# Tridiagonalising a graph Laplacian column by column: ScalarE nudges the next vector, m1 is formed earlier, the corrections move ahead

## Chip, cores and metric

One Trainium2 chip, one core. The time is the device time of the whole program in microseconds (us), the median of several runs. The engines are TensorE (PE in the profile; its weight loads PEld), VectorE (DVE), ScalarE (ACT), GpSimd (POOL) and SyncE (SP).

## What is computed

A graph layer through the eigenvectors of a normalised Laplacian, then a gated layer of experts, each with a layer norm before it and a residual. The change is in the first step of the eigenvectors' computation alone.

```python
deg = jnp.sum(A, axis=0) + jnp.sum(A, axis=1) - jnp.diagonal(A)
L_norm = d_inv_sqrt[:, None] * (jnp.diag(deg) - A) * d_inv_sqrt[None, :]
_, U = jnp.linalg.eigh(L_norm)                  # 512 x 512
agg = jnp.einsum('mn,bnd->bmd', U.T, features)  # 16 x 512 x 128
out = relu(agg @ W1 + b1) @ W2 + b2
x = x + jnp.einsum('nm,bmd->bnd', U, out)
x = x + experts(layernorm(x))                   # 8 experts, hidden size 512
```

## The kernel before

The kernel finds the eigenvectors in stages: `tridiagonalise` (lines 207 to 594) reduces the 512 x 512 matrix to three diagonals with Householder reflections, later stages find the eigenvalues, the vectors of the tridiagonal matrix and their transformation back, and then come the graph layer and the experts. All operands of `tridiagonalise` stay on the chip, in f32.

Its loop runs over 511 columns k. A vector of 512 is kept as 128 partitions x 4 blocks; as k grows, the number W of blocks below the diagonal falls from 4 to 1 (`shape_of`, line 196). For W of 4 or 3 the row products are made in two parts, otherwise in one (`parts_of`, line 201). Columns are gathered in panels of 32. Within a panel the matrix A is not updated; instead the t earlier columns of the panel enter as 2t = n correction terms, whose coefficients z are formed with the stored vectors V and W of the panel (tile VW). At a panel's end A is updated (lines 287 and 489).

One column, with the lines of the profile. VectorE makes the new vector x (L574) and its square (L520). TensorE multiplies the rows of A by x (L327, 32 output partitions a block) and sums the norm over partitions (L315). Meanwhile `vectors_of` on VectorE finishes V and W of the column before: L479 (V), L482 (m1, from the old column sums y and a_col), L485 and L486 (W; it signals w_ready). ScalarE copies the rows (L402), takes the root (L389), writes the pivot row of W (L406) and copies the corrections (L410) that TensorE formed from W and x (L338). VectorE turns the root into the scalars (L528 to L533). TensorE spreads the corrections z over all partitions (L347) and turns the copied rows into a column, one product a block (L350, into pcol). VectorE multiplies V and W by z (L540) and sums over the terms (L544) to y and a_col; at W of 1 or 2 the tile C that it sums also holds the column from pcol, copied by ScalarE (L415), at 3 and 4 it is added afterwards (L550). Dots of x, y and the pivot entry (L560, ScalarE's L419, L562) are summed over partitions by TensorE (L355). VectorE forms rym (L564) and nudges its entry at the next pivot by a tiny constant (L568), reads the dots (L571), and the next x follows (L574) from rym and ScalarE's xtm (L423, L424).

The order on each engine is the order of the code; engines wait for each other by semaphores, and `Order.then` (line 24) makes an engine wait for its own instruction. TensorE fills its pauses with products of zeros (`keep_clock`, L282): 1024 columns after the norm at W of 1 or 2, 2048 after the L350s, 1536 after L355, 512 columns an instruction.

## Time and profile before

| | |
|---|---|
| runs | 5074.14 us median of 3 (5070.9 to 5097.83) |
| profiled execution | 5064.1 us, span 5062.3 us, mean granted clock 0.853 |
| VectorE busy | 3726.9 us (74%), 17126 instructions |
| TensorE busy | 3537.9 us (70%), 20204 products |
| ScalarE busy | 2507.2 us (50%) |

Busy shares are averages over stages with different limits, and a large part of TensorE's busy time is the products of zeros. In the rows below, a group gives the busy time and the mean of one instruction, then the idle time of its engine just before it and, behind the arrows, what ended it; the idle time also holds the short hand-over from one instruction to the next.

### The profile page before, as it was taken

The page shows a single profiled execution, that of the slowest core. Times are in us where ns is not written, and L with a number is a line of the kernel's source. Part 1 is how long each engine was busy: PE and PEld are TensorE (multiplying, and loading weights), DVE is VectorE, ACT ScalarE, POOL GpSimd, SP SyncE. Part 2 cuts the span into 40 slices and gives each one's busy share as a digit, 9 for nine tenths or more (in the row PEclk, how much of TensorE's full clock was granted, in tenths as well). Part 3 has the DMA queues.
Part 4 walks back from the last instruction along what each step waited for, and adds up shares of the span by engine and source line. Part 5 has one row for each costly group of instructions (what it writes and reads, how often), then busy time and mean ns, then how long its engine had stood idle before and what let it go on. Part 6 is the DMA issues. An engine that isn't in the chain of part 4 may idle for free. (4 is left out here: it accounts for less than half of the span.)

```text
span 5062.3 us, 79789 instructions
## 1 busy us (share of the span) xinstructions
PE 3537.9 (70%) x20204; PEld 1778.7 (35%) x20204; DVE 3726.9 (74%) x17126; ACT 2507.2 (50%) x9471; POOL 1451.3 (29%) x4927
## 2 busy tenths in 40 slices
PE   7899999889988888878877434323240004999999
PEld 4455454444443433333333211101130002445554
DVE  6777787777777777776777788888888895545444
ACT  4666566666666666665666564666630000122121
POOL 0777777777777777000000000000000000000000
PEclk9999899999989999998899766666675557999999
DMA  0000000000000000000000000000000002000000
GB/s 9 2 2 2 1 2 2 1 1 2 1 1 1 1 1 1 1 1 1 1 1 1 1 0 1 0 0 0 0 1 0 0 0 54 0 5 9 7 7 9
DMA packets 17669, 16.81 MB, mean 3 GB/s; under 512 B 1880, under 2 KB 14560, under 8 KB 17248
## 3 DMA queue, kind: packets, MB, share of 16 engines
q1 hardware_dynamic: 17248, 12.02, 0.9%
q8 instruction: 163, 2.67, 0.2%
q14 instruction: 258, 2.11, 0.1%
HBM read 7.83 MB, written 4.19 MB: 2 GB/s over the span
## 5 line engine op out<-in xcount | busy, mean ns | idle before, releaser
L282 PE MATMUL h_trailing<-h_zeros 128*128 128x512 bf16 x4118 | 1169.7, 398 | 0.0
L282 PEld LDWEIGHTS h_trailing<-h_zeros 128*128 128x128 bf16 x4118 | 431.2, 126 | 204.6 <-issue 33.9
L847 PE MATMUL ev_pairs<-ev_sgn,ev_ident_bf 128*128 128x480 bf16 x256 | 125.6, 491 | 538.5 <-ACT ev_sgn L814 538.5
L1133 POOL TENSOR_SCALAR vec_upper<-colnum,rownum 128x128 f32<-128x128 f32 x1 | 0.6, 616 | 1701.8 <-SPq L1000 1701.8
L1603 PE MATMUL ffn_pE<-fWd,ffn_hT 128*128 128x512 f32 x1024 | 487.4, 630 | 0.8 <-ACT ffn_hT L1660 0.8
L327 PE MATMUL h_prow<-A,h_vp 128*32 128x256 f32 (+1 forms) x4336 | 449.2, 382 | 33.6 <-DVE A L499 11.0
L350 PE MATMUL h_dve_bank<-h_sel,h_rows 128*128 128x1 f32 x2552 | 390.1, 250 | 4.7 <-ACT h_rows L402 4.6
L697 POOL TENSOR_TENSOR leaf_qi<-leaf_q,leaf_minus 1x2 f32<-1x2 f32 x540 | 376.8, 698 | 42.2
L880 DVE SCALAR_TENSOR_TENSOR ev_H<-ev_H,ev_ne2s,ev_t 128x120 f32<-128x120 f32 x992 | 341.2, 344 | 35.4
L350 PEld LDWEIGHTS h_dve_bank<-h_sel,h_rows 128*128 128x128 f32 x2552 | 353.7, 195 | 24.0 <-issue 10.1
L802 ACT ACTIVATE ev_H<-ev_shift,ev_dk 128x120 f32<-128x120 f32 x1024 | 302.1, 384 | 59.4 <-DVEq L870 59.4
L402 ACT COPY h_rows<-h_prow 128x256 f32<-128x256 f32 (+3 forms) x766 | 252.8, 330 | 154.7 <-PE h_prow L327 152.3
L355 PE MATMUL h_dve_bank<-h_mvd,ones 128*128 128x3 f32 x1022 | 198.1, 264 | 187.3 <-DVEq L563 183.7
L879 DVE TENSOR_TENSOR ev_t<-ev_H 128x120 f32<-128x120 f32 x1024 | 289.4, 283 | 51.3 <-ACT ev_H L802 10.1
L355 PEld LDWEIGHTS h_dve_bank<-h_mvd,ones 128*128 128x128 f32 x1022 | 164.8, 198 | 433.1 <-DVEq L563 430.3
L1337 PE MATMUL bt_big<-ident,YT 128*128 128x128 f32 x16 | 3.6, 423 | 444.3 <-PEq L1742 444.3
L1603 PEld LDWEIGHTS ffn_pE<-fWd,ffn_hT 128*128 128x128 f32 x1024 | 203.3, 203 | 244.8 <-issue 242.7
L412 ACT ACTIVATE h_sc<-h_half_ident,scales 128x1 f32<-128x1 f32 x511 | 150.5, 295 | 272.6 <-DVEq L534 271.3
L347 PE MATMUL h_z_bank<-h_zr,h_sel_pivot 128*128 128x4 f32 (+30 forms) x990 | 205.6, 289 | 109.9 <-ACT h_zr L410 97.7
L419 ACT ACTIVATE h_sa<-h_ya,h_sc 128x1 f32<-128x1 f32 x511 | 150.5, 294 | 251.1 <-DVE h_ya L544 249.6
L814 ACT ACTIVATE ev_sgn<-ev_H,ev_tiny 128x3960 bf16<-128x3960 f32 (+2 forms) x40 | 118.2, 2954 | 249.8 <-DVEq L895 241.7
L847 PEld LDWEIGHTS ev_pairs<-ev_sgn,ev_ident_bf 128*128 128x128 bf16 x256 | 31.3, 122 | 598.1 <-ACT ev_sgn L814 558.7
(505 smaller groups left out, 8166.7 us busy)
## 6 DMA issues: line engine op xcount, KB each, us to landing
out_y<-X SPq DMA_DIRECT2D x16, 256.0 KB, 2.3
fWd<-in_L_ffn_Wd SPq DMA_DIRECT2D x8, 256.0 KB
A<-in_adj SPq DMA_DIRECT2D x1, 1024.0 KB, 5.2
fW<-in_L_ffn_W SPq DMA_DIRECT2D x1, 256.0 KB
gW<-in_L_gnn_W SPq DMA_DIRECT2D x2, 64.0 KB
X<-in_x SPq DMA_DIRECT2D x4, 0.5 KB, 9.9
gb<-in_L_gnn_b SPq DMA_DIRECT2D x1, 64.0 KB
gb<-in_L_gnn_b SPq DMA_DIRECT2D x1, 0.5 KB
```

Of the source, the lines that this page charges most:

```text
L282: nc.tensor.matmul(spare[:, 0:n], zeros[:, 0:P], zeros[:, 0:n], start=True, stop=True)
L327: last = mm(prow[32 * i:32 * i + 32, part, lo:hi], x[:, w0 + i, :], A[:, w0 + i, lo:hi], start=True, stop=True)
L347: mm(zz[:, :, 0:n], sel_pivot[:, W - 1, p:p + 1].broadcast_to([P, P]), zr[:, :, 0:n], start=True, stop=True).then_inc(S["z_ready"], 1)
L350: last = mm(pcol[:, c:c + 1], rows[:, c * P:(c + 1) * P], sel[:, W - 1:W], start=True, stop=True)
L355: mm(pd, ones[:], mvd[:], start=True, stop=True).then_inc(S["dots_ready"], 1)
L402: copy(rows[0:32 * W, lo:hi], prow[0:32 * W, part, lo:hi]).then_inc(S["rows_copied"], 1)
L697: then(tt(qi[:, i, :], q[:, i, :], Lf.minus[:], ALU.pow))
L802: last = nc.scalar.activation(H[:, r + 1, :], flat(shift[:]), ACT.Identity, bias=dk[:, r:r + 1], scale=-1.0)
L847: nc.tensor.matmul(out, ident_bf[:], rows(at + 1), start=True, stop=False)
L879: c.then(v.tensor_tensor(t[:], H[:, i + 1, :], H[:, i, :], ALU.mult))
L880: c.then(v.scalar_tensor_tensor(H[:, i + 1, :], prev, ne2s[:, i:i + 1], t[:], ALU.mult, ALU.add))
L1603: last = nc.tensor.matmul(pE[:, c % 2, h, :], hT[:, t % 2, j, c * P:(c + 1) * P], G.fWd[:, j, h * N:(h + 1) * N], start=(j == 0), stop=(j ...
```

## The change

On VectorE, m1 is formed in the column whose sums it needs (at W of 1 or 2 just before L562, at 3 or 4 after rym), and no longer in `vectors_of`. The nudge is an instruction of ScalarE between two new semaphores, rym_ready and nudged; the next x waits for it. At W of 3 or 4 the second part's row products come in two halves with the correction products between them; ScalarE copies the corrections before the second part's rows; the product that forms z follows at once. At 1 or 2 the corrections come after the products of the column, summed at once on all 128 partitions by products whose weights are x repeated over 128 columns; the pivot's part comes from the identity's column in the same way. ScalarE's two instructions for them go there, and its copy of the column and the store of V come ahead of the scalars.

```diff
+                def corrections():
+                    pe.wait_ge(S["rows_copied"], parts_before[k] + len(parts) - 1)
+                    pe.wait_ge(S["w_ready"], k)
+                    for i in range(W):
+                        last = mm(zrow[len(parts) - 1][32 * i:32 * i + 32, 0:n], x[:, w0 + i, :], WVn[:, w0 + i, :],
+                                  start=True, stop=True)
+                    last.then_inc(S["zrow_ready"], 1)
+
+                def corrections_everywhere():
+                    pe.wait_ge(S["w_ready"], k)
+                    for i in range(W):
+                        mm(zz[:, 0, 0:n], x[:, w0 + i, 0:1].broadcast_to([P, P]), WVn[:, w0 + i, :],
+                           start=(i == 0), stop=(i == W - 1))
+                    mm(zz[:, 1, 0:n], ident[:, p:p + 1].broadcast_to([P, P]), WVn[:, w0, :],
+                       start=True, stop=True).then_inc(S["z_ready"], 1)
...
-                    for i in range(W):
-                        last = mm(prow[32 * i:32 * i + 32, part, lo:hi], x[:, w0 + i, :], A[:, w0 + i, lo:hi],
-                                  start=True, stop=True)
+                    halves = [(lo, hi)]
+                    if n and part:
+                        halves = [(lo, (lo + hi) // 2), ((lo + hi) // 2, hi)]
+                    for half, (first, end) in enumerate(halves):
+                        if half:
+                            corrections_everywhere() if direct else corrections()
+                        for i in range(W):
+                            last = mm(prow[32 * i:32 * i + 32, part, first:end], x[:, w0 + i, :],
+                                      A[:, w0 + i, first:end], start=True, stop=True)
                     last.then_inc(S["rows_ready"], 1)
                     if n and part == 0:
                         norm()
-                if n:
-                    if W <= 2:
-                        keep_clock(FILL_ROWS)
-                    pe.wait_ge(S["rows_copied"], parts_before[k] + len(parts) - 1)
-                    pe.wait_ge(S["w_ready"], k)
-                    for i in range(W):
-                        last = mm(zrow[len(parts) - 1][32 * i:32 * i + 32, 0:n], x[:, w0 + i, :], WVn[:, w0 + i, :],
-                                  start=True, stop=True)
-                    last.then_inc(S["zrow_ready"], 1)
+                if n and len(parts) == 1:
+                    keep_clock(FILL_ROWS)
+                if n and not direct:
+                    pe.wait_ge(S["zrow_copied"], z_before[k] + 1)
+                    mm(zz[:, :, 0:n], sel_pivot[:, W - 1, p:p + 1].broadcast_to([P, P]), zr[:, :, 0:n],
+                       start=True, stop=True).then_inc(S["z_ready"], 1)
                 if k:
                     pe.wait_ge(S["dots_taken"], k)
                 for part, (lo, hi) in enumerate(parts):
                     pe.wait_ge(S["rows_copied"], parts_before[k] + part + 1)
-                    if n and part == len(parts) - 1:
-                        pe.wait_ge(S["zrow_copied"], z_before[k] + 1)
-                        mm(zz[:, :, 0:n], sel_pivot[:, W - 1, p:p + 1].broadcast_to([P, P]), zr[:, :, 0:n],
-                           start=True, stop=True).then_inc(S["z_ready"], 1)
                     for c in range(lo // P, hi // P):
                         last = mm(pcol[:, c:c + 1], rows[:, c * P:(c + 1) * P], sel[:, W - 1:W],
                                   start=True, stop=True)
                 last.then_inc(S["pcol_ready"], 1)
+                if n and len(parts) == 1:
+                    corrections_everywhere()
                 keep_clock(FILL_DOTS)
...
+                def corrections_copied():
+                    act.wait_ge(S["zrow_ready"], z_before[k] + 1)
+                    o.settle()
+                    copy(zr[0:32 * W, 0, 0:n], zrow[len(parts) - 1][0:32 * W, 0:n]).then_inc(S["zrow_copied"], 1)
+
                 for part, (lo, hi) in enumerate(parts):
+                    if n and not direct and part:
+                        corrections_copied()
                     act.wait_ge(S["rows_ready"], parts_before[k] + part + 1)
                     copy(rows[0:32 * W, lo:hi], prow[0:32 * W, part, lo:hi]).then_inc(S["rows_copied"], 1)
                     if n and part == 0:
                         square_root()
-                        act.wait_ge(S["w_ready"], k)
-                        o.plain(line(zr[:, 1, 0:n], WV[:, w0, 0:n], ACT.Identity, scale=ident[:, p:p + 1]))
-                if n:
-                    act.wait_ge(S["zrow_ready"], z_before[k] + 1)
-                    o.settle()
-                    copy(zr[0:32 * W, 0, 0:n], zrow[len(parts) - 1][0:32 * W, 0:n]).then_inc(S["zrow_copied"], 1)
-                act.wait_ge(S["scalars_ready"], k + 1)
-                o.plain(line(es, half_ident[:, p:p + 1], ACT.Identity, scale=G.s_b[:, k:k + 1]))
+                        if not direct:
+                            act.wait_ge(S["w_ready"], k)
+                            o.plain(line(zr[:, 1, 0:n], WV[:, w0, 0:n], ACT.Identity, scale=ident[:, p:p + 1]))
                 if n and W <= 2:
                     act.wait_ge(S["pcol_ready"], k + 1)
                     copy(C[:, 0, w0:NC, 0], pcol[:, w0:NC]).then_inc(S["pcol_copied"], 1)
+                if k and W <= 2:
+                    v_stored(k - 1)
+                act.wait_ge(S["scalars_ready"], k + 1)
+                o.plain(line(es, half_ident[:, p:p + 1], ACT.Identity, scale=G.s_b[:, k:k + 1]))
                 o.plain(line(c0, G.tau_b[:, k:k + 1], ACT.Identity, scale=0.5))
+                if W > 2:
+                    o.plain(line(c1, G.tau_b[:, k:k + 1], ACT.Identity, scale=G.s_b[:, k:k + 1]))
+                    if k:
+                        v_stored(k - 1)
                 o.settle()
                 act.wait_ge(S["a_col_ready"], k + 1)
                 line(sa[:, 1:2], a_col[:, w0:w0 + 1], ACT.Identity, scale=es).then_inc(S["a_pivot_in"], 1)
                 x = vp[:, k % 2, :, 0]
-                o.then(line(masked_tau, below[:, p, 0:1], ACT.Identity, scale=G.tau_b[:, k:k + 1]))
+                masked = o.plain(line(masked_tau, below[:, p, 0:1], ACT.Identity, scale=G.tau_b[:, k:k + 1]))
                 if W > 1:
-                    o.plain(line(xtm[:, w0 + 1:NC], x[:, w0 + 1:NC], ACT.Identity, scale=G.tau_b[:, k:k + 1]))
-                o.then(line(xtm[:, w0:w0 + 1], x[:, w0:w0 + 1], ACT.Identity, scale=masked_tau))
-                act.sem_inc(S["xtm_ready"], 1)
-                o.plain(line(c1, G.tau_b[:, k:k + 1], ACT.Identity, scale=G.s_b[:, k:k + 1]))
-                if k:
-                    v_stored(k - 1)
-                o.settle()
+                    line(xtm[:, w0 + 1:NC], x[:, w0 + 1:NC], ACT.Identity,
+                         scale=G.tau_b[:, k:k + 1]).then_inc(S["xtm_ready"], 1)
+                o.upto(masked)
+                line(xtm[:, w0:w0 + 1], x[:, w0:w0 + 1], ACT.Identity, scale=masked_tau).then_inc(S["xtm_ready"], 1)
+                if k + 1 < COLUMNS:
+                    w1, _, p1 = shape_of(k + 1)
+                    nudged = rym[:, w1:w1 + 1]
+                    act.wait_ge(S["rym_ready"], k + 1)
+                    line(nudged, ident[:, p1:p1 + 1], ACT.Identity, scale=-NUDGE, bias=nudged).then_inc(S["nudged"], 1)
+                if W <= 2:
+                    o.then(line(c1, G.tau_b[:, k:k + 1], ACT.Identity, scale=G.s_b[:, k:k + 1]))
...
-                o.plain(stt(m1[:, blocks], a_col[:, blocks], s, y[:, blocks], ALU.mult, ALU.add))
                 o.settle()
                 dve.wait_ge(S["dots_taken"], k + 1)
...
                 o.plain(stt(junk[:, 1, blocks], x, 1.0, y[:, blocks], ALU.mult, ALU.mult, accum_out=mvd[:, 0:1]))
+                if W <= 2:
+                    o.plain(stt(m1[:, blocks], a_col[:, blocks], s, y[:, blocks], ALU.mult, ALU.add))
                 dve.wait_ge(S["a_pivot_in"], k + 1)
                 o.then(stt(mvd[:, 1:3], y[:, w0:w0 + 1].broadcast_to([P, 2]), first, sa[:], ALU.mult, ALU.add))
                 dve.sem_inc(S["dots_in"], 1)
-                o.then(stt(rym[:, blocks], y[:, blocks], r, below[:, p, 0:W], ALU.mult, ALU.mult))
-                if k + 1 < COLUMNS:
-                    w1, _, p1 = shape_of(k + 1)
-                    nudged = rym[:, w1:w1 + 1]
-                    o.plain(stt(nudged, ident[:, p1:p1 + 1], -NUDGE, nudged, ALU.mult, ALU.add))
+                stt(rym[:, blocks], y[:, blocks], r, below[:, p, 0:W], ALU.mult, ALU.mult).then_inc(S["rym_ready"], 1)
+                if W > 2:
+                    o.plain(stt(m1[:, blocks], a_col[:, blocks], s, y[:, blocks], ALU.mult, ALU.add))
                 o.settle()
                 dve.wait_ge(S["dots_ready"], k + 1)
                 ts(op, pd[:, 0:1], r, pd[:, 1:2], ALU.mult, ALU.add).then_inc(S["dots_read"], 1)
                 dve.wait_ge(S["dots_read"], k + 1)
-                dve.wait_ge(S["xtm_ready"], k + 1)
+                dve.wait_ge(S["xtm_ready"], xtm_before[k] + min(W, 2))
+                dve.wait_ge(S["nudged"] if k + 1 < COLUMNS else S["rym_ready"], k + 1)
                 stt(x_next, xtm[:, blocks], op, rym[:, blocks], ALU.mult, ALU.subtract).then_inc(S["x_ready"], 1)
```

TensorE at two blocks, one column within a panel (h_prow holds row products and corrections, h_dve_bank the column and the dots, h_z_bank is z, h_trailing takes the fills). Before:

```order
L315 MATMUL h_norm_bank<-h_mvn,ones 128x2 [waits h_norm_in]
L282 MATMUL h_trailing<-h_zeros 128x512 x2
L338 MATMUL h_prow<-h_VW,h_vp 32x32 [waits h_w_ready,h_rows_copied]
L338 MATMUL h_prow<-h_VW,h_vp 32x32
L347 MATMUL h_z_bank<-h_zr,h_sel_pivot 128x2x32 [waits h_zrow_copied,h_rows_copied,h_dots_taken]
L350 MATMUL h_dve_bank<-h_sel,h_rows 128x1 x2
L282 MATMUL h_trailing<-h_zeros 128x512 x4
```

With the change:

```order
L319 MATMUL h_norm_bank<-h_mvn,ones 128x2 [waits h_norm_in]
L285 MATMUL h_trailing<-h_zeros 128x512 x2
L369 MATMUL h_dve_bank<-h_sel,h_rows 128x1 [waits h_rows_copied,h_dots_taken]
L369 MATMUL h_dve_bank<-h_sel,h_rows 128x1
L332 MATMUL h_z_bank<-h_VW,h_vp 128x32 [waits h_w_ready]
L332 MATMUL h_z_bank<-h_VW,h_vp 128x32
L334 MATMUL h_z_bank<-h_VW,ident 128x32
L285 MATMUL h_trailing<-h_zeros 128x512 x4
```

The products of the column stand first, right behind the two fills; the corrections follow them and wait for w_ready alone.

ScalarE at two blocks, the same place, from the copy of the rows to the pivot's entry (h_C is the tile that L544 sums, h_sa the pivot's entry, h_sc the small scalars). Before:

```order
L402 COPY h_rows<-h_prow 64x256 [waits h_rows_ready]
L389 ACTIVATE h_sc<-h_norm_bank,h_guard 128x1 [waits h_norm_ready]
L406 ACTIVATE h_zr<-h_VW,ident 128x30 [waits h_w_ready]
L410 COPY h_zr<-h_prow 64x30 [waits h_act_order,h_zrow_ready]
L412 ACTIVATE h_sc<-h_half_ident,scales 128x1 [waits h_scalars_ready]
L415 COPY h_C<-h_dve_bank 128x2 [waits h_pcol_ready]
L416 ACTIVATE h_sc<-inverses 128x1
L419 ACTIVATE h_sa<-h_ya,h_sc 128x1 [waits h_a_col_ready,h_act_order]
```

With the change:

```order
L431 COPY h_rows<-h_prow 64x256 [waits h_rows_ready]
L411 ACTIVATE h_sc<-h_norm_bank,h_guard 128x1 [waits h_norm_ready]
L439 COPY h_C<-h_dve_bank 128x2 [waits h_pcol_ready]
L392 COPY V<-h_VW 128x2 [waits h_w_ready]
L443 ACTIVATE h_sc<-h_half_ident,scales 128x1 [waits h_scalars_ready]
L444 ACTIVATE h_sc<-inverses 128x1
L451 ACTIVATE h_sa<-h_ya,h_sc 128x1 [waits h_a_col_ready,h_act_order]
L453 ACTIVATE h_sc<-h_below,inverses 128x1
L455 ACTIVATE h_xtm<-h_vp,inverses 128x1
L458 ACTIVATE h_xtm<-h_vp,h_sc 128x1 [waits h_act_order]
L463 ACTIVATE h_rym<-ident,h_rym 128x1 [waits h_rym_ready]
L465 ACTIVATE h_sc<-inverses,scales 128x1
```

The copy into h_C and the store of V moved ahead of the instruction that waits for scalars_ready; the two writes of h_zr are gone, and the nudge (L463) stands behind xtm.

TensorE at four blocks, from the norm to the column. Before:

```order
L315 MATMUL h_norm_bank<-h_mvn,ones 128x2 [waits h_norm_in]
L327 MATMUL h_prow<-A,h_vp 32x256 x4
L338 MATMUL h_prow<-h_VW,h_vp 32x32 [waits h_w_ready,h_rows_copied]
L338 MATMUL h_prow<-h_VW,h_vp 32x32 x3
L350 MATMUL h_dve_bank<-h_sel,h_rows 128x1 [waits h_rows_copied,h_dots_taken]
L350 MATMUL h_dve_bank<-h_sel,h_rows 128x1
L347 MATMUL h_z_bank<-h_zr,h_sel_pivot 128x2x32 [waits h_zrow_copied,h_rows_copied]
L350 MATMUL h_dve_bank<-h_sel,h_rows 128x1 x2
```

With the change:

```order
L319 MATMUL h_norm_bank<-h_mvn,ones 128x2 [waits h_norm_in]
L353 MATMUL h_prow<-A,h_vp 32x128 x4
L325 MATMUL h_prow<-h_VW,h_vp 32x30 [waits h_w_ready,h_rows_copied]
L325 MATMUL h_prow<-h_VW,h_vp 32x30 x3
L353 MATMUL h_prow<-A,h_vp 32x128 x4
L362 MATMUL h_z_bank<-h_zr,h_sel_pivot 128x2x30 [waits h_zrow_copied]
L369 MATMUL h_dve_bank<-h_sel,h_rows 128x1 [waits h_rows_copied,h_dots_taken]
L369 MATMUL h_dve_bank<-h_sel,h_rows 128x1
L369 MATMUL h_dve_bank<-h_sel,h_rows 128x1 [waits h_rows_copied]
L369 MATMUL h_dve_bank<-h_sel,h_rows 128x1
```

The corrections stand between two halves of 128 columns, and the product into h_z_bank is ahead of both parts of the column.

## Rows read from the trace of the kernel before

**Rows 1.** Windows of line 574, once a column: window, length, DVE busy (count), PEclk, DMA.

```profile
48.00:776.00 728.00, 28.88 (x127) 0.96 0.01 2
776.00:1493.00 717.00, 28.92 (x128) 0.92 0.01 1
1493.00:2190.00 697.00, 28.63 (x128) 0.98 0.00 1
2190.00:2856.00 666.00, 28.10 (x128) 0.93 0.00 1
2350.00:2500.00 150.00, 5.49 (x25) 0.74 0.00 1
2550.00:2700.00 150.00, 6.59 (x30) 1.00 0.00 1
```

**Rows 2.** Groups of DVE instructions, 1493:2190, two blocks; columns as on the page.

```profile
L544 DVE TENSOR_REDUCE h_ya<-h_C 128x4 f32<-128x252 f32 (+30 forms) x124 | 36.1, 291 | 28.4 <-ACT h_C L415 27.6
L540 DVE TENSOR_TENSOR h_C<-h_VW,h_z_bank 128x248 f32<-128x248 f32 (+30 forms) x124 | 35.8, 288 | 19.4 <-PE h_z_bank L347 1.7 <-DVE inverses L533 0.5
```

**Rows 3.** Groups of DVE instructions, 2190:2856, one block.

```profile
L571 DVE TENSOR_SCALAR h_sc<-h_dve_bank,inverses 128x1 f32<-128x1 f32 x128 | 36.1, 282 | 11.9 <-PE h_dve_bank L355 6.2
...
L544 DVE TENSOR_REDUCE h_ya<-h_C 128x2 f32<-128x126 f32 (+30 forms) x124 | 27.8, 224 | 24.5 <-ACT h_C L415 20.6
```

**Rows 4.** Timeline, two blocks, one column: start, duration, engine, line, operation, idle before.

```profile
1757.66 0.59 PE L282 MATMUL h_trailing<-h_zeros 128*128 128x512 bf16 x2
...
1759.11 0.56 PE L350 MATMUL h_dve_bank<-h_sel,h_rows 128*128 128x1 f32 x4
1759.16 0.17 DVE L533 RECIPROCAL inverses<-scales 128x2 f32<-128x2 f32 x1
...
1759.47 0.29 DVE L540 TENSOR_TENSOR h_C<-h_VW,h_z_bank 128x128 f32<-128x128 f32 x1
```

**Rows 5.** Groups of DVE instructions, 776:1493, three blocks.

```profile
L540 DVE TENSOR_TENSOR h_C<-h_VW,h_z_bank 128x372 f32<-128x372 f32 (+31 forms) x125 | 44.4, 356 | 29.4 <-PE h_z_bank L347 22.7
```

**Rows 6.** Groups of DVE instructions, 48:776, four blocks.

```profile
L540 DVE TENSOR_TENSOR h_C<-h_VW,h_z_bank 128x16 f32<-128x16 f32 (+30 forms) x123 | 51.6, 420 | 24.8 <-PE h_z_bank L347 16.2
```

**Rows 7.** Timeline, one block, one column.

```profile
2275.74 0.26 ACT L389 ACTIVATE h_sc<-h_norm_bank,h_guard 128x1 f32<-128x1 f32 x1
2275.99 0.23 DVE L486 TENSOR_SCALAR h_VW<-h_m,inverses 128x2 f32<-128x2 f32 x1
2276.13 0.15 DVE L528 RECIPROCAL h_sc<-h_sc 128x1 f32<-128x1 f32 x1
...
2278.50 0.22 DVE L562 SCALAR_TENSOR_TENSOR h_mvd<-h_ya,ident,h_sa 128x2 f32<-128x2 f32 x1 [0.22 <-ACT h_sa L419]
...
2278.84 0.39 PE L355 MATMUL h_dve_bank<-h_mvd,ones 128*128 128x3 f32 x2 [0.39 <-DVEq L563]
2278.87 0.22 DVE L564 SCALAR_TENSOR_TENSOR h_rym<-h_ya,inverses,h_below 128x1 f32<-128x1 f32 x1
...
2279.12 0.16 DVE L568 SCALAR_TENSOR_TENSOR h_rym<-ident,h_rym 128x1 f32<-128x1 f32 x1
...
2279.33 0.28 DVE L571 TENSOR_SCALAR h_sc<-h_dve_bank,inverses 128x1 f32<-128x1 f32 x1
2279.65 0.22 DVE L574 SCALAR_TENSOR_TENSOR h_vp<-h_xtm,h_sc,h_rym 128x1 f32<-128x1 f32 x1
```

**Rows 8.** Timeline, three blocks, one column.

```profile
872.17 0.26 ACT L389 ACTIVATE h_sc<-h_norm_bank,h_guard 128x1 f32<-128x1 f32 x1
872.42 0.23 DVE L486 TENSOR_SCALAR h_VW<-h_m,inverses 128x6 f32<-128x6 f32 x1
872.56 0.15 DVE L528 RECIPROCAL h_sc<-h_sc 128x1 f32<-128x1 f32 x1
```

**Rows 9.** Page, costliest groups: products that turn the copied rows into a column.

```profile
L350 PE MATMUL h_dve_bank<-h_sel,h_rows 128*128 128x1 f32 x2552 | 390.1, 250 | 4.7 <-ACT h_rows L402 4.6
```

**Rows 10.** Groups of ScalarE instructions, whole span.

```profile
L366 ACT ACTIVATE h_sc<-h_dve_bank,t_b,h_sc 128x1 f32<-128x1 f32 x511 | 179.7, 352 | 17.0
```

13 lines of the change are left out of this document (9 added, 4 removed).

## The prediction

> **What bounds the kernel now.** I read the page's totals first, then windows over the column loop, then the groups of VectorE instructions stage by stage, then single columns in order of time. In [rows 1] the loop of 511 columns takes 728 + 717 + 697 + 666 = 2808 us of the span of 5062.3, one stretch for each number of row blocks (four, three, two, one); the rest is code that the change leaves alone. So only a column's length matters, about 5.5 us, and it is a chain: new vector, norm, square root, scalars (L528 to L533), corrections (L540, L544), dots (L562, L355), new vector (L571, L574). VectorE runs most of it; what counts is where it stands idle because another engine ended last. The reader sees this behind the second bar: L544 waits 28.4 us at two blocks and 24.5 at one, almost all for ScalarE's copy L415 [rows 2, 3]; L540 waits 29.4 us at three blocks and 24.8 at four, mostly for the product L347 [rows 5, 6].
>
> **The change part by part.** Two floors first. An instruction that waits only for its predecessor on VectorE starts 0.04 us after it: L571 ends at 2279.33 + 0.28 = 2279.61, L574 starts at 2279.65 [rows 7]. L540 starts 0.14 behind the end of L533, which is followed by a signal (1759.33 to 1759.47) [rows 4].
>
> *Copy of the column at one and two blocks.* The products L350 now come before the corrections, so L415 (now L439) is done long before L544 needs it; it was queued behind L412, which waits for the scalars. L544's idle time falls to the floor: 28.4 - 124 x 0.04 = 23.4 us and 24.5 - 124 x 0.04 = 19.5 us [rows 2, 3], together **-42.9**. Next in line is L544's own predecessor L540. About 4% of the two-block and 14% of the one-block time is at the low clock (twice what 0.98 and 0.93 lack of 1) [rows 1]; there TensorE is the late one, the gain is not to be had, and such columns wait about twice as long: 2 x (23.4 x 0.04 + 19.5 x 0.14) = 7, so **+7**.
>
> *Corrections at one and two blocks.* Two ScalarE instructions and the products L338 and L347 go; at two blocks six products (each f32 product shows as two instructions: two for each block of x, two for the pivot) follow four L350s. They must end by 1759.43. The two fills end at 1757.66 + 0.59 = 1758.25; one product takes 0.25 and four together 0.56 [rows 4, 9], so each further one adds (0.56 - 0.25) / 3 = 0.10, and ten end at 1758.25 + 0.25 + 9 x 0.10 = 1759.40. That is just in time. With 0.56 / 4 = 0.14 each they end at 1759.65 and cost 0.22 x 124 = 27 us. I take 0, since the row of four is of the same kind; 27 is the upper bound, and below 0 it cannot go, as L533 holds L540 there anyhow.
>
> *Corrections between the halves at three and four blocks.* The product that forms z no longer stands behind the rows' second part and the first L350s, and ScalarE copies the corrections before the second part. L540 falls to its floor: 29.4 - 125 x 0.14 = 11.9 and 24.8 - 123 x 0.14 = 7.6 [rows 5, 6]: **-19.5**. The second half of the rows comes later; its cover is L540 and L544, 0.36 to 0.42 us each at these sizes (44.4 / 125 and 51.6 / 123), before the column is wanted.
>
> *m1 early.* Before the square root's result is used, VectorE loses one instruction. At one and three blocks L528 is held by L486, not by the root: the root ends at 2276.00 and 872.43, L528 could start 0.04 later and starts at 2276.13 and 872.56 [rows 7, 8]. Independent neighbours start 0.14 apart (L486, L528), so taking m1 out moves L486 by at least the 0.09 needed: 0.09 x 248 = **-22.3**. At four and two blocks the root is last, and I take nothing. In its new place m1 costs nothing at one and two blocks: L562 idles 0.22 for ScalarE, and an instruction of this kind lasts 0.22 (L564). At three and four it follows L564, ends at about 2279.31 on this column's clock and would let L571 start at 2279.35 instead of 2279.33: at most 0.02 x 255 = 5 us, and I take 0.
>
> *Nudge by ScalarE.* L568 ends at 2279.28, L355 at 2279.23, L571 starts at 2279.33 [rows 7]. If L568 were last, 0.05 x 511 = 26 us could come of it; I take 0, because the waits of L571 that have a name are put down to L355 [rows 3]. The new wait: rym is ready at 2279.09; hand-over, ScalarE's instruction and hand-over must end by 2279.65. With the longest such row, 0.35 [rows 10], and 0.10 for each hand-over (L355's end to L571) that is 2279.64: just covered. Behind it on ScalarE stand c1 and the scalars of w, which wait for L571 anyway.
>
> *ScalarE's order at three and four blocks.* c1 and the store of V now stand before the pivot's entry, which waits for both. Their cover is L540 plus L544, and it is thin where these sums are short, in the first columns of a panel: 8 panels x 5 columns x 0.1 = **+4**, an estimate; between 0 and 8 x 5 x 0.35 = 14.
>
> *The clock.* Between 2350 and 2500 the granted clock is 0.74, and 25 columns pass in place of 30 [rows 1]. So 2 x 0.26 x 150 = 78 us at the lower of the two levels (1.2 GHz) lost 5 columns of 5.0 us, 0.32 us for each. Over the loop 2 x (0.04 x 728 + 0.08 x 717 + 0.02 x 697 + 0.07 x 666) = 294 us stand at that level and cost 94; 173 of them, 55 us, at three and four blocks. There the change moves a part of the row products into the pause behind them, with no less work in a shorter column. I take a quarter of 55: **-14**; bounds 0.32 x 294 = 94 either way.
> The Trainium skill, TensorE: Matmul & The Clock Gate, section on a second failure mode (psum-queue depth-cycling), says that frequent short idle times between groups of matmuls make the clock swing between half and full rate. By that rule the longer pause before L355 at one and two blocks speaks against the change; the swings are in [rows 1], and what they would cost is a rival below.
>
> Sum: -42.9 + 7 - 19.5 - 22.3 + 4 - 14 = -88. The profiled execution took 5064.1 us (span 5062.3 and 1.8 around it): 4976. The median of the runs shown is 10 above it, so **4986**. A measurement can tell about 0.5%, 25 us, from no change.
>
> **Rivals.** (a) *The clock holds.* Shorter columns keep TensorE denser, and some 60 of the remaining 80 us come back: 4926. For it: a column's fills stay while it gets shorter. Against: 0.98 at two blocks leaves little there [rows 1].
> (b) *ScalarE's hand-over ends last.* The cover of the nudge is used up at 0.10 a hand-over [rows 7, 10]; if 0.1 us more is lost in each of 511 columns, 51 us go: 5037.
> (c) *The copy's wait stays.* If L415's successor is no earlier, because L350 now waits for something else at one and two blocks, 42.9 are not gained: 5029. Against it: by the program L350 waits for the copied rows and the scalars of the column before, which the two fills outlast.
> (d) *Slower: TensorE's loads at two blocks.* If the ten products run one after the other at 0.25 us [rows 9], they end at 1758.25 + 2.5 = 1760.75. L544 then starts at 1760.75 + 0.04 + 0.29 + 0.04 = 1761.12 where it started at 1759.76 + 28.4 / 124 = 1759.99 [rows 2, 4]: +1.13 x 124 = 140. With the 23.4 and the clock's 14 not gained, -88 + 23.4 + 14 + 140 = +89: 5163. It decides from 1759.43 on. Against it: four L350s take 0.56, not 1.0 [rows 4].
> (e) *Slower: the clock falls more often.* TensorE's corrections end earlier than before and L355 comes after a longer pause; if the time at the low level doubles, -88 + 14 + 94 = +20: 5094. For it: the falls at one block, 0.74 over 150 us [rows 1].
>
> **How the numbers follow.** The forecast has 0.63 (its own range 4955 to 5020), (a) 0.14, (b) 0.06, (c) 0.06, (d) 0.05, (e) 0.06. Within 25 us of 5074 means 5049 to 5099. Faster: forecast, (a), and nearly all of (b) and (c), 0.86; the same: the rest of these and most of (e), 0.08; slower: (d) and a little of (e), 0.06. The range from 4930 to 5045 leaves out half of (a), (d), (e) and a sliver more, under 0.2.
>
> **What would show it.** Right: L544's idle time at one and two blocks near 5 us each, with no copy named; L540's at three and four blocks near 17; L528 waiting for the root at one and three blocks; the loop at about 2720 us. Wrong: L540 waiting for the z products at two blocks (d), the final vector instruction (L610) waiting for ScalarE (b), ScalarE's pivot entry late in more than the first columns of a panel, or PEclk below 0.92 in any of the four stretches (e).

## The result, and the profile after

The changed kernel takes 4937.05 us (median of four runs, 4934.51 to 4939.99); the kernel before took 5072.52 beside it (four runs, 5035.22 to 5097.83). The ratio is 0.9706, with a 95% interval from 0.9665 to 0.9748: faster, and by more than forecast. The forecast was 4986, its range began at 4930 for a kernel before of 5074, and 0.9706 x 5074 is 4925, just outside.

| us | before | changed |
|---|---|---|
| median of the runs | 5072.52 | 4937.05 |
| profiled execution | 5064.1 | 4934.51 |
| its span | 5062.3 | 4932.7 |
| mean granted clock | 0.853 | 0.872 |

The final vector instruction, L574 before, is L610 now. The windows of this line in the changed kernel, from the first column's end to the last, one for four, three, two and one blocks (window, length, VectorE's busy time in it, PEclk, which is TensorE's granted clock as a share of its upper level, and DMA):

```profile
54.00:765.00 711.00, 28.81 (x127) 0.99 0.01 2
765.00:1435.00 670.00, 28.87 (x128) 0.99 0.01 2
1435.00:2099.00 664.00, 28.92 (x129) 1.00 0.00 1
2099.00:2719.00 620.00, 27.88 (x127) 0.96 0.00 1
```

The same four stretches of the kernel before, cut where its columns change (54 to 783, 1495, 2193 and 2852), are 729, 712, 698 and 659 us long: 18 + 42 + 34 + 39 = 133 us went in the loop (the whole span fell by 129.6). And PEclk rose in each stage: it was 0.96, 0.92, 0.98 and 0.93 [rows 1].

The groups of VectorE instructions of the changed kernel, two blocks first, then one, three and four (busy us, mean ns of one | idle us ahead of them, and what ended it):

```profile
L606 DVE TENSOR_SCALAR h_sc<-h_dve_bank,inverses 128x1 f32<-128x1 f32 x129 | 36.4, 282 | 31.0 <-PE h_dve_bank L376 31.0
L579 DVE TENSOR_REDUCE h_ya<-h_C 128x4 f32<-128x12 f32 (+30 forms) x124 | 35.9, 290 | 4.4 <-DVE h_C L575 0.2
L575 DVE TENSOR_TENSOR h_C<-h_VW,h_z_bank 128x8 f32<-128x8 f32 (+30 forms) x124 | 35.7, 288 | 18.7 <-DVE inverses L568 0.5 <-PE h_z_bank L334 0.4
...
L606 DVE TENSOR_SCALAR h_sc<-h_dve_bank,inverses 128x1 f32<-128x1 f32 x127 | 35.8, 282 | 33.2 <-PE h_dve_bank L376 33.2
...
L579 DVE TENSOR_REDUCE h_ya<-h_C 128x2 f32<-128x6 f32 (+30 forms) x123 | 27.5, 224 | 4.2
...
L563 DVE RECIPROCAL h_sc<-h_sc 128x1 f32<-128x1 f32 x127 | 20.7, 163 | 4.5 <-ACT h_sc L411 4.4
...
L575 DVE TENSOR_TENSOR h_C<-h_VW,h_z_bank 128x12 f32<-128x12 f32 (+30 forms) x124 | 43.9, 354 | 19.0 <-PE h_z_bank L362 1.6
...
L563 DVE RECIPROCAL h_sc<-h_sc 128x1 f32<-128x1 f32 x128 | 21.0, 164 | 1.9 <-ACT h_sc L411 1.7
...
L575 DVE TENSOR_TENSOR h_C<-h_VW,h_z_bank 128x16 f32<-128x16 f32 (+30 forms) x124 | 52.2, 421 | 18.8 <-DVE inverses L568 1.0 <-PE h_z_bank L362 0.2
```

L579 is the L544 of before: its idle time fell from 28.4 and 24.5 us [rows 2, 3] to 4.4 and 4.2, and no copy is named. L575 is L540: 18.8 and 19.0 us at four and three blocks, from 24.8 and 29.4 [rows 5, 6]; the forecast's floor was 17. One idle time grew: L606, the L571 of before, waits 33.2 us at one block where it waited 11.9 [rows 3], and 31.0 at two where the kernel before shows 6.8:

```profile
L571 DVE TENSOR_SCALAR h_sc<-h_dve_bank,inverses 128x1 f32<-128x1 f32 x128 | 36.1, 282 | 6.8 <-PE h_dve_bank L355 0.6 <-DVE h_rym L568 0.4
```

To split the 133 us, the ends of the 511 final steps are sorted by stage and by a column's place in its panel. A stage has four columns of each place. Four times the shortest of them, summed, is called the **undisturbed** time; what the columns take beyond it is the **excess**, which holds the falls of the clock; a panel's first column, which holds the update, is left apart. A loss that all four columns share stays in the undisturbed time. Each row below comes from one profiled execution, and the excess of a stage scatters by some 10 us: at one block it is 24 and 11 in e1 and e11, which are one kernel, and 23 and 34 in the kernel before and in e12, which have the same code there.

| run (times in us) | median | undisturbed | excess at 4, 3, 2, 1 blocks | sum |
|---|---|---|---|---|
| before | 5074 | 2564 | 18, 31, 13, 23 | 85 |
| changed | 4937 | 2497 | 7, 6, 4, 11 | 29 |
| e7_before_fill | 5013 | 2564 | 5, 13, 5, 2 | 26 |
| e9_before_handover | 4957 | 2482 | 25, 21, 4, 3 | 53 |
| e12_before_halves | 5034 | 2558 | 10, 16, 8, 34 | 69 |
| e1_no_halves | 4957 | 2497 | 20, 11, 3, 24 | 58 |
| e11_no_halves_again | 4973 | 2498 | 25, 13, 9, 11 | 57 |
| e2_old_34 | 4965 | 2497 | 29, 6, 3, 9 | 46 |
| e6_pad | 5068 | 2593 | 20, 9, 14, 12 | 54 |
| e3_old_12 | 4982 | 2529 | 10, 15, 7, 16 | 48 |
| e5_late_m1 | 4977 | 2520 | 13, 19, 3, 11 | 46 |
| e4_dve_nudge | 4980 | 2526 | 15, 14, 6, 5 | 41 |
| e8_handover | 4791 | 2372 | 4, 9, 1, 5 | 19 |
| e10_handover_fill | 4785 | 2375 | 4, 3, 1, 1 | 8 |

So the change took 67 us of undisturbed time, 56 of excess and 9 or 10 in the panels' first columns.

### The profile page after: what moved, and what is told of

It reads as the page before. It is cut to its first block and busy times, and to the rows that moved or that the text cites. A ratio compares the mean times of both kernels' runs of the same rounds, so it can differ in the third digit from the quotient of the medians.

```text
span 4932.7 us, 80910 instructions
## 1 busy us (share of the span) xinstructions
PE 3406.5 (69%) x21602; PEld 1799.3 (36%) x21932; DVE 3657.5 (74%) x16616; ACT 2485.7 (50%) x9485; POOL 1439.4 (29%) x4927
## 5 line engine op out<-in xcount | busy, mean ns | idle before, releaser
L285 PE MATMUL h_trailing<-h_zeros 128*128 128x512 bf16 x3790 | 1052.6, 384 | 21.3 <-issue 0.8
L353 PE MATMUL h_prow<-A,h_vp 128*32 128x256 f32 (+1 forms) x6064 | 485.9, 312 | 39.2 <-DVE A L534 11.0
L285 PEld LDWEIGHTS h_trailing<-h_zeros 128*128 128x128 bf16 x4118 | 420.7, 123 | 190.7 <-issue 9.8
L376 PE MATMUL h_dve_bank<-h_mvd,ones 128*128 128x3 f32 x1022 | 196.6, 262 | 258.6 <-DVEq L600 255.1
L369 PEld LDWEIGHTS h_dve_bank<-h_sel,h_rows 128*128 128x128 f32 x2552 | 336.8, 192 | 62.9 <-issue 42.6
L376 PEld LDWEIGHTS h_dve_bank<-h_mvd,ones 128*128 128x128 f32 x1022 | 156.0, 191 | 506.8 <-DVEq L600 505.2
L369 PE MATMUL h_dve_bank<-h_sel,h_rows 128*128 128x1 f32 x2552 | 334.0, 241 | 4.6 <-ACT h_rows L431 4.6
L915 DVE TENSOR_TENSOR ev_t<-ev_H 128x120 f32<-128x120 f32 x1024 | 289.8, 283 | 52.0 <-ACT ev_H L838 10.1
L353 PEld LDWEIGHTS h_prow<-A,h_vp 128*32 128x32 f32 x6064 | 162.4, 109 | 297.5 <-DVE h_vp L610 272.1
L451 ACT ACTIVATE h_sa<-h_ya,h_sc 128x1 f32<-128x1 f32 x511 | 150.5, 294 | 161.9 <-DVE h_ya L579 153.5
```

The lines of the kernel that those rows point to most:

```text
L285: nc.tensor.matmul(spare[:, 0:n], zeros[:, 0:P], zeros[:, 0:n], start=True, stop=True)
L353: last = mm(prow[32 * i:32 * i + 32, part, first:end], x[:, w0 + i, :], A[:, w0 + i, first:end], start=True, stop=True)
L369: last = mm(pcol[:, c:c + 1], rows[:, c * P:(c + 1) * P], sel[:, W - 1:W], start=True, stop=True)
L376: mm(pd, ones[:], mvd[:], start=True, stop=True).then_inc(S["dots_ready"], 1)
L915: c.then(v.tensor_tensor(t[:], H[:, i + 1, :], H[:, i, :], ALU.mult))
```

## The experiments

The question is the 56 us. Theory P: the products' new places hold TensorE's clock. Theory L: a shorter column with the same products and fills is denser, wherever they stand. Theory C: the profile of before was a bad one by chance. The kernel before, timed beside each group of runs, gave medians of 5064.92 (e1, e2, e3, e5), 5079.88 (e4, e6, e7, e8) and 5084.17 us (e9 to e12), so C is out: the profiled 5064.1 is no bad one. The changed kernel was timed in none of these groups. A difference between its median and theirs can hold some 20 us of the group; the undisturbed time does not move with it (2497, 2497 and 2498 in e1, e2 and e11, from two groups).

### What the clock alone is worth: e7_before_fill

```diff
-FILL_ROWS, FILL_DOTS, FILL_NEXT, FILL_PANEL = 1024, 2048, 1536, 1536
+FILL_ROWS, FILL_DOTS, FILL_NEXT, FILL_PANEL = 1024, 2560, 1536, 1536
```

> The kernel before, with 512 more columns of fill (2560 in place of 2048) behind the column's products, in the pause ahead of the product that sums the dots; nothing else. This prices the clock by itself. If the falls of the clock cost the kernel before what its columns take beyond the shortest of their kind (85 us) and the fills hold it: 5066 less 40 to 70, so 4995 to 5025, with the shortest columns as before (sum 2564 us). If the excess has another cause: 5066, or up to 10 us more where the pause is shorter than the added fill. Placement and length both allow the first.

Measured: 5012.74 us, ratio 0.9889 (0.9843 to 0.9935). Its windows of the final step, as above:

```profile
54.00:769.00 715.00, 29.09 (x128) 0.99 0.01 2
769.00:1463.00 694.00, 28.88 (x128) 0.98 0.01 2
1463.00:2151.00 688.00, 28.63 (x128) 1.00 0.00 1
2151.00:2788.00 637.00, 27.65 (x127) 0.99 0.00 1
```

The undisturbed time is that of before to the microsecond, and the excess fell by 60: so some 60 of the 85 us are the clock's, and that is about what the change could win by it. The rest of the way from 5013 to 4937, 76 us, is what the change does to the chain.

### A shorter column, nothing moved on TensorE: e9_before_handover

```diff
-                o.then(dv.reciprocal(G.inverses[:, :, k], G.scales[:, :, k]))
-                dve.sem_inc(S["scalars_ready"], 1)
+                dv.reciprocal(G.inverses[:, :, k], G.scales[:, :, k]).then_inc(S["scalars_ready"], 1)
+                dve.wait_ge(S["scalars_ready"], k + 1)
...
-                o.settle()
                 act.wait_ge(S["a_col_ready"], k + 1)
+                o.settle()
```

(and likewise for the dots and for L571.)

> The kernel before with the hand-overs of the run e8_handover alone, as far as they do not touch TensorE: VectorE counts up the semaphores of the scalars and of the dots itself, the waits of the final step and of the pivot's entry are called in the other order; every product and fill, their order and their sizes are those of before. It shortens the column without moving anything on TensorE: about 0.15 us a column (0.06 at the pivot's entry, 0.06 at the dots, the rest at L571 as far as L568 lets it), 60 to 100 us on the shortest columns. Theory L (a shorter column with the same products and fills keeps the clock up): the excess over the shortest columns falls from 85 to about 35 us as well, so 5072 - 75 - 50 = 4947 us. Theory P (placement): the excess stays near 85, 4997.

Measured: 4957.34 us, ratio 0.978 (0.9708 to 0.9851), 82 us less of undisturbed time. Its windows:

```profile
54.00:770.00 716.00, 29.00 (x128) 0.95 0.01 2
770.00:1456.00 686.00, 29.16 (x129) 0.95 0.01 1
1456.00:2118.00 662.00, 28.71 (x128) 1.00 0.00 1
2118.00:2730.00 612.00, 27.65 (x126) 0.99 0.00 1
```

Its groups of VectorE instructions, L540 at four and at three blocks:

```profile
L540 DVE TENSOR_TENSOR h_C<-h_VW,h_z_bank 128x16 f32<-128x16 f32 (+30 forms) x124 | 52.2, 421 | 33.9 <-PE h_z_bank L347 33.6
...
L540 DVE TENSOR_TENSOR h_C<-h_VW,h_z_bank 128x12 f32<-128x12 f32 (+30 forms) x124 | 43.9, 354 | 36.1 <-PE h_z_bank L347 35.6
```

The stages part company. At two and one blocks the excess went from 13 and 23 us to 4 and 3 with every product in its old order. At one block that is more than the scatter, and speaks for L; at two it points the same way, but e12, with the code of before there, has 8. At four blocks PEclk is 0.95 and the excess no smaller, at three it is 21 of 31: there the shorter column helps little. z ends last there now (L347 is named for almost all of L540's wait), so what TensorE loses may land on VectorE; no run tests that.

### The products between the halves: e12, e1, e11, e2

e12_before_halves puts the changed order of three and four blocks into the kernel before, alone:

```diff
+                    halves = [(lo, hi)]
+                    if n and part:
+                        halves = [(lo, (lo + hi) // 2), ((lo + hi) // 2, hi)]
+                    for half, (first, end) in enumerate(halves):
+                        if half:
+                            corrections()
...
+                if n and W > 2:
+                    pe.wait_ge(S["zrow_copied"], z_before[k] + 1)
+                    mm(zz[:, :, 0:n], sel_pivot[:, W - 1, p:p + 1].broadcast_to([P, P]), zr[:, :, 0:n],
```

> The kernel before with one part of the change alone: at three and four blocks the corrections stand between the halves of the second row part, ScalarE copies them before it copies that part, and the product that forms z stands ahead of the column's products. The prediction's term for it is 19.5 us by the wait of L540 alone: 5050. Theory P: on top of it the clock's excess at four and three blocks falls from 18.4 and 31.0 to about 7 each: 5015 to 5030. Theory L: the excess goes only as far as the column gets shorter, 5045 to 5060.

Measured: 5034.15 us, ratio 0.9911 (0.9875 to 0.9946). Its windows:

```profile
54.00:773.00 719.00, 29.16 (x128) 0.99 0.01 2
773.00:1463.00 690.00, 28.84 (x128) 0.97 0.01 2
1463.00:2154.00 691.00, 28.74 (x128) 0.99 0.00 1
2154.00:2822.00 668.00, 27.77 (x127) 0.91 0.00 1
```

At four blocks PEclk is 0.99 and the excess 10, at three 0.97 and 16 (from 31); the undisturbed time fell by 7. At one block nothing was changed, and the excess is 34 where it was 23: that is the scatter. So the order is worth its clock more than its wait.

e1_no_halves undoes the split in the changed kernel:

```diff
-                    if n and part:
-                        halves = [(lo, (lo + hi) // 2), ((lo + hi) // 2, hi)]
...
+                    if n and part:
+                        corrections()
```

> The changed kernel, but at three and four blocks the second part of the row products is one piece again, with the corrections behind it; the product that forms z still stands ahead of the column's products and ScalarE still copies the corrections first. Time that the falls of the clock cost (the sum over columns of what a column takes beyond the shortest of its kind) was 18.4 and 31.0 us at four and three blocks before and is 7.3 and 6.4 in the changed kernel. Theory P (placement: row products now stand in what was TensorE's pause, and hold its clock): the excess comes back, +36 us, 4970 to 4990 us, PEclk in the first two stages near 0.96 and 0.92. Theory L (length: the same products and fills in a shorter column are denser): the column is hardly longer, the clock stays; only z is later where L575 then waits for it, 0 to 15 us: 4937 to 4952. Theory C (the clock of the one profiled execution before was chance): as L.

> The run e1_no_halves once more, because its profile had as much excess in a stage that it does not change (24 us at one block, 11 in the changed kernel) as in those that it does (20 and 11 at four and three, 7 and 6 in the changed kernel). If the second part in one piece is the cause of the 20 us that it lost: 4 blocks again at 15 to 25 us, one block anywhere from 8 to 25. If the falls are scattered by chance over the loop: four blocks near 7, other stages up.

Measured: 4957.27 and 4972.66 us, 20 and 36 more than with halves; the two are one kernel, and the medians of before beside them differ by 19 us as well. The undisturbed time is the same to a microsecond. At four blocks the excess is 20 and 25 (PEclk 0.96 and 0.95 for 0.99), at three 11 and 13 (0.98 and 0.97 for 0.99); at one block 24 and 11 in two runs of one kernel. The loss at four blocks came both times, so it is the split's.

e2_old_34 takes all of the old order at three and four blocks (TensorE's and ScalarE's) into the changed kernel; of its edit, beside the lost halves:

```diff
-                    pe.wait_ge(S["zrow_copied"], z_before[k] + 1)
-                    mm(zz[:, :, 0:n], sel_pivot[:, W - 1, p:p + 1].broadcast_to([P, P]), zr[:, :, 0:n],
-                       start=True, stop=True).then_inc(S["z_ready"], 1)
+                    corrections()
...
+                    if n and not direct and part == len(parts) - 1:
+                        pe.wait_ge(S["zrow_copied"], z_before[k] + 1)
...
-                    if n and not direct and part:
-                        corrections_copied()
...
-                if W > 2:
-                    o.plain(line(c1, G.tau_b[:, k:k + 1], ACT.Identity, scale=G.s_b[:, k:k + 1]))
```

> The changed kernel with TensorE's and ScalarE's order of three and four blocks as in the kernel before (corrections after the whole second part, z between the column's products, c1 and the store of V late); one and two blocks, m1 early and the nudge stay changed. Of the undisturbed column the stages of four and three blocks had lost 1.3 and 15.2 us and the columns at panel ends 7.8. Theory P: these 24 come back and the clock's 36: 4997. Theory L: 24 come back, and the clock's loss only at three blocks, where the column gets longer, about half of 25: 4973. Theory C: 24 alone: 4961. Forecast of the prediction for this part (19.5 less 4): 4953.

Measured: 4964.84 us, 28 more. At four blocks the excess is 29; at three it is 6, as in the changed kernel, without the halves and with m1 early (e1 and e11 have 11 and 13): there the shorter column may be enough. Over all runs with the fills of before, four blocks have an excess of 18 to 29 us without the halves (before, e9, e1, e11, e2), and with them of 7 to 13 (changed, e12, e3, e5), 15 and 20 where the column is longer (e4, e6). The 15 us of undisturbed time that the run's expectation put down to z at three blocks did not come back; 12.4 of them belong to m1 (e5, below).

TensorE's groups of instructions show the pauses that changed. Before, the dots' product at four blocks, then z's and the dots' at two:

```profile
L355 PE MATMUL h_dve_bank<-h_mvd,ones 128*128 128x3 f32 x254 | 49.5, 265 | 50.6 <-DVEq L563 48.8
...
L347 PE MATMUL h_z_bank<-h_zr,h_sel_pivot 128*128 128x4 f32 (+30 forms) x248 | 50.4, 284 | 45.1 <-ACT h_zr L410 45.1
L355 PE MATMUL h_dve_bank<-h_mvd,ones 128*128 128x3 f32 x256 | 49.1, 262 | 57.8 <-DVEq L563 57.8
```

The changed kernel, the dots' product at four blocks and at two:

```profile
L376 PE MATMUL h_dve_bank<-h_mvd,ones 128*128 128x3 f32 x254 | 48.8, 262 | 34.6 <-DVEq L600 32.8
...
L376 PE MATMUL h_dve_bank<-h_mvd,ones 128*128 128x3 f32 x256 | 49.2, 262 | 83.4 <-DVEq L600 83.4
```

The run e12_before_halves, the dots' product at four blocks:

```profile
L368 PE MATMUL h_dve_bank<-h_mvd,ones 128*128 128x3 f32 x254 | 49.0, 263 | 24.5 <-DVEq L582 23.1
```

The run e1_no_halves at four blocks, z's product and the dots':

```profile
L360 PE MATMUL h_z_bank<-h_zr,h_sel_pivot 128*128 128x4 f32 (+30 forms) x248 | 54.1, 299 | 41.4 <-ACT h_zr L423 41.4
...
L374 PE MATMUL h_dve_bank<-h_mvd,ones 128*128 128x3 f32 x254 | 49.0, 263 | 27.2 <-DVEq L598 25.2
```

At four blocks TensorE stood idle ahead of the dots' product for 50.6 us, with the halves for 34.6 (24.5 in e12). The halves alone are not the reason: in e1 it is 27.2. But there TensorE also waits 41.4 us ahead of z's product, which now stands in front of the column; the halves put row products into that pause, and 8.9 us are left of it in the changed kernel. At two blocks two pauses of 45.1 + 57.8 became one of 83.4.

### The column made longer: e6_pad

```diff
                 o.plain(ts(sg, nrm[:, 1:2], 0.0, 0.5, ALU.is_ge, ALU.subtract))
+                o.then(dv.reciprocal(rcp, root))
```

> The changed kernel with one more VectorE instruction on the chain of every column: the root's reciprocal is formed twice, some 0.16 + 0.04 us, so that TensorE's order and products are those of the changed kernel in a column that is about as long as before. Theory P (where the products stand holds the clock): the chain alone, 511 x 0.20 = 102: 5039 us, excess over the shortest columns near 29 us as now. Theory L (a shorter column with the same products and fills holds it): the excess comes back to 60 to 85 us: 5070 to 5095.

Measured: 5067.5 us, 130 more. Of it 95 are the chain. The excess of the profiled execution is 54, with the halves in place: not P's 29, and a little under L's 60 to 85. That execution is some 15 us faster than the median; whether the 15 are excess too was not measured. By stage it rose at four blocks (7 to 20) and at two (4 to 14); at three and one (6 to 9, 11 to 12) it did not, beyond the scatter. So at four blocks, where the changed column is hardly shorter than before (661 us undisturbed for 662), the halves hold the clock (e12, e1, e11, e2), and a longer column undid that in e6's one profile. At two and one blocks the signs are for length (e6 at two, e9 at one), each from one profile. At three blocks the excess fell with the halves alone (e12, 31 to 16) and without them (e1, e11, e2, 6 to 13): what each is worth there stays open.

### The terms of the chain: e3, e5, e4

e3_old_12 puts the old order of one and two blocks back, of which ScalarE's part:

```diff
-                    act.wait_ge(S["pcol_ready"], k + 1)
-                    copy(C[:, 0, w0:NC, 0], pcol[:, w0:NC]).then_inc(S["pcol_copied"], 1)
-                if k and W <= 2:
-                    v_stored(k - 1)
+                    corrections_copied()
...
+                if n and W <= 2:
+                    act.wait_ge(S["pcol_ready"], k + 1)
+                    copy(C[:, 0, w0:NC, 0], pcol[:, w0:NC]).then_inc(S["pcol_copied"], 1)
```

e5_late_m1 puts m1 back into the code ahead of the root:

```diff
-                if W <= 2:
-                    o.plain(stt(m1[:, blocks], a_col[:, blocks], s, y[:, blocks], ALU.mult, ALU.add))
...
+                o.plain(stt(m1[:, blocks], a_col[:, blocks], s, y[:, blocks], ALU.mult, ALU.add))
                 o.settle()
                 dve.wait_ge(S["dots_taken"], k + 1)
```

> The changed kernel with TensorE's and ScalarE's order of one and two blocks as in the kernel before (corrections formed in rows of 32, copied by ScalarE and spread by a product between the column's products; the copy of the column behind es; V stored late); three and four blocks, m1 early and the nudge stay changed. The prediction's terms for this part, 42.9 less 7, make 4973 with the clock as it is now; the undisturbed column lost 21.7 and 28.8 us in these stages, of which 11 at one block by m1: 4977. Theories P and L: the clock's 9.0 and 11.8 us of two and one block come back as well: 4993 to 4998. Theory C: 4977. If the copy's wait was not what held the column, 4937 to 4945.

> The changed kernel with m1 formed behind V and W's first vector again, ahead of the square root's use, as before; all else changed. The prediction's term is 0.09 us for each of 248 columns at one and three blocks: 4959. Theory L: the column is longer at one and three blocks, so the clock falls more often there too, up to half of what it gained (12 + 6): 4959 to 4977. Theory P: the clock holds, 4959. If the square root ended last anyway at every size: 4937. If m1 in its new place costs something at two and four blocks, less than 4937.

Measured: e3 4981.9 us, e5 4977.22. In the groups of VectorE instructions of e3, the copy's wait is back at two blocks and at one (L582 is L579):

```profile
L582 DVE TENSOR_REDUCE h_ya<-h_C 128x4 f32<-128x12 f32 (+30 forms) x124 | 35.9, 290 | 19.8 <-ACT h_C L444 12.1
...
L582 DVE TENSOR_REDUCE h_ya<-h_C 128x2 f32<-128x6 f32 (+30 forms) x123 | 27.5, 224 | 21.0 <-ACT h_C L444 15.0
```

and the undisturbed time is 14 and 16 us longer there; the remaining 14 of its 45 are excess and panels' first columns. Both are less than expected: 31 us of chain where 40 had been counted, and a median nearer C's 4977 than the 4993 to 4998 of P and L, since the excess of two and one blocks rose by 8 us only. (The edit also moves one wait ahead of z's product at three and four blocks; the undisturbed time there stayed, the excess was 10 and 15.) In e5 the undisturbed time grew by 12.4 at three blocks and 10.1 at one, and about 1 at four and none at two: 22.5 where 22.3 were forecast. The median rose by 40. The excess rose by 17, most of it at three blocks (6 to 19), where the column is longer by 0.1 us. That fits L, but a rise of 13 in one profile is little more than the scatter, and at one block, where the column grew nearly as much, there was none. So m1 is worth 22 us of chain; that the other 18 of the 40 are falls of the clock is likely, not shown.

e4_dve_nudge puts the nudge back on VectorE.

```diff
+                    o.plain(stt(nudged, ident[:, p1:p1 + 1], -NUDGE, nudged, ALU.mult, ALU.add))
...
-                    line(nudged, ident[:, p1:p1 + 1], ACT.Identity, scale=-NUDGE, bias=nudged).then_inc(S["nudged"], 1)
```

> The changed kernel with the nudge on VectorE again, behind the product that forms rym; all else changed. The prediction's term is 0: 4937 us. Its upper bound says that taking it from VectorE gained up to 0.05 us for each of 511 columns: 4963. Theory L (the clock falls with a column's length): the column is no longer, so 4937 as well.

Measured: 4979.76 us, 43 more; both theories had 4937. The undisturbed time is 15 us longer at four blocks and 15 at three, and unchanged at two and one. At four and three blocks m1 stands behind rym now, so VectorE has two instructions between the dots and L606. With the nudge there as well, its 0.16 us for 255 columns, they outlast the dots' product: in the trace of e4 L605 starts 0.04 us behind m1 and 0.23 behind the dots' product, where L606 of the changed kernel starts 0.11 behind the latter. The groups at four and three blocks (L605 is L606) show less of a wait than the 14.3 and 15.3 us of the changed kernel:

```profile
L605 DVE TENSOR_SCALAR h_sc<-h_dve_bank,inverses 128x1 f32<-128x1 f32 x127 | 35.8, 282 | 9.1 <-PE h_dve_bank L376 4.6
...
L605 DVE TENSOR_SCALAR h_sc<-h_dve_bank,inverses 128x1 f32<-128x1 f32 x128 | 36.1, 282 | 9.3 <-PE h_dve_bank L376 4.7 <-DVE h_m L602 0.2
```

So at three and four blocks m1's new place needs the nudge's: with the nudge on VectorE it costs 30 us of chain.

### A faster version: e8_handover and e10_handover_fill

One column of the changed kernel at one block, from the timeline (start, duration, engine, line):

```profile
2616.83 0.20 DVE L579 TENSOR_REDUCE h_ya<-h_C 128x2 f32<-128x38 f32 x1
...
2617.11 0.29 ACT L451 ACTIVATE h_sa<-h_ya,h_sc 128x1 f32<-128x1 f32 x1 [0.18 <-DVE h_ya L579]
...
2617.44 0.22 DVE L599 SCALAR_TENSOR_TENSOR h_mvd<-h_ya,ident,h_sa 128x2 f32<-128x2 f32 x1
...
2617.78 0.38 PE L376 MATMUL h_dve_bank<-h_mvd,ones 128*128 128x3 f32 x2 [0.92 <-DVEq L600]
...
2618.27 0.28 DVE L606 TENSOR_SCALAR h_sc<-h_dve_bank,inverses 128x1 f32<-128x1 f32 x1 [0.24 <-PE h_dve_bank L376]
2618.59 0.22 DVE L610 SCALAR_TENSOR_TENSOR h_vp<-h_xtm,h_sc,h_rym 128x1 f32<-128x1 f32 x1
```

L376 ends at 2618.16 and L606 starts at 2618.27, although its settled instructions ended long before; L599 starts some 0.04 behind L451. The difference is in the code: where the wait that ends last is called behind another, or a signal of its own stands between, 0.09 to 0.15 us pass. e8_handover changes these places as e9 does, and in the norm too, forms the sign later and takes 256 columns out of two fills:

```diff
-                o.then(stt(mvd[:, 1:3], y[:, w0:w0 + 1].broadcast_to([P, 2]), first, sa[:], ALU.mult, ALU.add))
-                dve.sem_inc(S["dots_in"], 1)
+                stt(mvd[:, 1:3], y[:, w0:w0 + 1].broadcast_to([P, 2]), first, sa[:], ALU.mult,
+                    ALU.add).then_inc(S["dots_in"], 1)
...
-                o.settle()
                 dve.wait_ge(S["dots_ready"], k + 1)
```

> The changed kernel with shorter hand-overs and the same products: where VectorE's instruction is waited for by another engine, it counts up that engine's semaphore itself (norm, scalars, dots) in place of a signal behind it; L606 and L451 have the wait that ends last called first or alone; the sign is formed behind the next step; 256 columns of fill less at two places. In the profile of the changed kernel L575 starts 0.146 us behind L568, L606 0.114 behind L376, L451 0.095 behind L579, L376 0.110 behind L599, L319 0.117 behind L556, where other instructions with one wait start 0.035 to 0.04 behind. If these differences go on every column: 0.11 + 0.07 + 0.06 + 0.07 + 0.05 (the sign) = 0.36 us, and 0.08 more at one and three blocks for the norm: 184 + 20, so about 4735 us. If another engine ends last as soon as VectorE is earlier (z at two to four blocks): half, 4835. Theory L: the excess falls below 29 us, up to 20 more to gain. If each wait costs what it costs wherever it stands: 4937.

Measured: 4790.96 us, ratio to the kernel before 0.9451 (0.9402 to 0.9499). The same stretch in it (L605 is L606):

```profile
2484.04 0.20 DVE L578 TENSOR_REDUCE h_ya<-h_C 128x2 f32<-128x38 f32 x1
...
2484.29 0.29 ACT L451 ACTIVATE h_sa<-h_ya,h_sc 128x1 f32<-128x1 f32 x1
...
2484.62 0.22 DVE L599 SCALAR_TENSOR_TENSOR h_mvd<-h_ya,ident,h_sa 128x2 f32<-128x2 f32 x1
...
2484.89 0.39 PE L376 MATMUL h_dve_bank<-h_mvd,ones 128*128 128x3 f32 x2 [0.75 <-DVE h_mvd L599]
...
2485.32 0.28 DVE L605 TENSOR_SCALAR h_sc<-h_dve_bank,inverses 128x1 f32<-128x1 f32 x1 [0.35 <-PE h_dve_bank L376]
2485.64 0.22 DVE L609 SCALAR_TENSOR_TENSOR h_vp<-h_xtm,h_sc,h_rym 128x1 f32<-128x1 f32 x1
```

1.76 us from the sums to the final step became 1.60. The undisturbed time is 125 us less, 0.25 for each of 495 columns, of 0.36 expected and 0.08 more for the norm at one and three blocks. The norm's 0.08 was not there, since L319 still starts 0.12 behind L556, nor the sign's 0.05: from the root's reciprocal to the end of the scalars it is 1.20 us in both. At two blocks L574 starts 0.107 behind z, which now ends last and whose wait is called second. The rest of the shortfall was not traced.

e10_handover_fill goes on from there:

```diff
-                keep_clock(FILL_DOTS)
+                keep_clock(FILL_DOTS + (512 if W <= 2 else 256))
...
+                if n and W == 2:
+                    dve.wait_ge(S["z_ready"], z_before[k] + 1)
                 dve.wait_ge(S["scalars_ready"], k + 1)
```

> The run e8_handover with two waits more called in the order in which they end (z ahead of the scalars at two blocks, where L574 starts 0.107 us behind z; the copied rows ahead of the dots taken, where L369 starts 0.145 behind the copy), and 512 columns more of fill at one and two blocks, 256 at three and four, in the pause ahead of the dots' product, which is 0.79, 0.50, 0.15 and 0.30 us there. Of the shortest columns up to 0.07 + 0.09 us go at two blocks: 9 to 20 us. The excess of 19 us goes to about 8 if the fills hold the clock: 4791 - 15 - 11 = 4765. If the larger fills delay the product: 4791 or more.

Measured: 4785.48 us, ratio 0.9426 (0.9362 to 0.9491). With the larger fills the excess is 8 us and PEclk 0.99, 1.00, 1.00 and 1.00. The undisturbed time did not fall. A column of its timeline at two blocks tells why:

```profile
1706.47 0.37 PE L334 MATMUL h_z_bank<-h_VW,ident 128*128 128x6 f32 x2
1706.77 0.17 DVE L569 RECIPROCAL inverses<-scales 128x2 f32<-128x2 f32 x1
...
1707.05 0.18 DVE L579 TENSOR_TENSOR h_C<-h_VW,h_z_bank 128x24 f32<-128x24 f32 x1
```

z ends at 1706.84, ahead of the scalars at 1706.94, whose wait is called second here, and L579 starts 0.11 behind them. z's wait behind the scalars' again, with the earlier z, would join the two; that was not tried.

## Why the prediction was wrong, point by point

**The clock is the step that failed**: "There the change moves a part of the row products into the pause behind them ... I take a quarter of 55: -14". Measured: 85 - 29 = 56, and the loop is 2665 us where the prediction's sign of being right was 2720. The prediction had the excess's whole size nearly right (94 by the granted clock, 85 by the columns). Two things were wrong. The gain was looked for at four and three blocks alone, where it was 11 + 25 rather than 14; at two and one blocks, where nothing was counted, it was 9 + 12, with a shorter column as the likely cause (e9 has as much with no product moved). And "a quarter" was taken, with no row behind the share, where two thirds of the whole went. The mechanism that was named is there at four blocks: with the halves out, the excess is 20, 25 and 29 us. How the rest divides between place and length the runs do not settle. Rival (a) had a shorter column and 60 us of it, and was given 0.14.

The swings that the rule of the Trainium skill (TensorE: Matmul & The Clock Gate, section on a second failure mode) was cited for are in [rows 1], but I read it by the length of the last pause, which did grow at two blocks (57.8 to 83.4 us), and took it to speak against the change. PEclk rose there from 0.98 to 1.00, so that reading fell. Two pauses had become one, and 102.9 us of them 83.4; which of the two counts, no run here tells. Rival (e) rested on it.

**The copy at one and two blocks**: right. -42.9 + 7 forecast; the undisturbed time fell by 21.7 at two blocks and by 28.8 at one, of which 10.1 are m1's (e5): 40.4. Putting the old order back into the changed kernel (e3) gives 31 of them; the other 9 were not traced. L544's wait went to its floor.

**Corrections at one and two blocks**: 0 was right. L575's 18.7 us at two blocks are the 124 x 0.14 = 17 of the floor, z is named for 0.4; rival (d) is out.

**Corrections between the halves**: the idle time of L540 fell by 6.0 + 10.4 of the 19.5, but e1, e2 and e12 show hardly any of it in undisturbed columns (0, 0 and 7 us). As a term of the chain it failed: a wait summed over all columns was taken for a wait of every column. Sorted as the undisturbed time is, L540's idle time in the kernel before is 20.6 and 23.2 us at four and three blocks and 17.9 and 18.1 in the changed one, 7.8 less; the rest of the wait stood in the longer columns. What the order is worth beyond that shows in the excess, at four blocks above all.

**m1 early**: right, 22.5 for 22.3; not forecast were some 18 us more in the median of e5, probably the clock's.

**Nudge**: 0 was right by itself, but as a cover it was worth 30 us at three and four blocks (e4), which the step on m1 took for granted ("at most 0.02 x 255 = 5 us"). The time that it freed at two and one blocks turned into a wait: L606's idle time grew from 6.8 to 31.0 and from 11.9 to 33.2 us, 0.17 to 0.19 a column, about the length of the nudge (0.16) with its hand-over. Rival (b) is out.

**c1 and the store of V**: +4, not seen apart; with L540's 7.6 it forecast 4 us gained at four blocks, and 1.3 undisturbed and 3.6 in panels' first columns were.

Sum without the clock: -73.7 forecast (-81 without the +7 for low-clock columns), -67 and 9 to 10 at panels' first columns measured. That these are close is in part luck: the halves' 19.5 were hardly there, and the first columns' gain was in no term of its own.

## What to carry to other kernels

Where more fill alone raises an engine's granted clock, as here in e7, the clock is a term of its own, and a change to the chain can move it: here 67 us of chain came with 56 of clock. Price it first, with a run that only adds fill: 60 us came from one number. Then look at the order of waits: e8, with signals made by the instruction itself and the last-ending wait called first, gained 146 us on the changed kernel, more than this whole change.

## What the runs showed that was not expected

- The place of a wait in the code costs time. With the last-ending wait called first and the signal made by the instruction itself, an instruction starts 0.03 to 0.05 us behind its releaser (L605, L451 and L376 of e8, and L574 except at two blocks); called second, or behind a signal, 0.09 to 0.15 (L606, L451, L376 and L575 of the changed kernel, L579 of e10 at two blocks). e9, which changes no fill, took 82 us of undisturbed time off the kernel before in this way, and e8, with two smaller fills, 125 off the changed one.
- The kernel before spread over 5035.2 to 5128.7 us in 37 runs, the changed one over 4934.5 to 4940.0 and e10 over 4783.5 to 4787.6, four runs each. The spread did not follow the profile's excess throughout: e1, with 58 us of it, spread over 8 us, and e8, with 19, over 26.
